# Cross-attention and quantised feed-forward: heads interleaved over the partitions, the causal triangle cut by GpSimd, a table of its own for the first and the last turn

**Profile.** One profiled execution on the slowest core, in us unless ns is written; L12 is line 12 of the kernel. 1 busy time (PEld: TensorE's weight loads), 2 busy tenths in 40 slices (PEclk: granted clock), 3 DMA queues, 4 the chain that ended last, 5 costly groups with the idle time before them and its releaser, 6 DMA issues.

```text
span 1693.1 us, 24224 instructions
## 1 busy us (share of the span) xinstructions
PE 1498.7 (89%) x9104; PEld 715.6 (42%) x9104; DVE 1264.9 (75%) x2335; ACT 905.8 (53%) x1192; POOL 215.2 (13%) x284
## 2 busy tenths in 40 slices
PE   4799999999999999974899999999999601999997
PEld 2244454554545454431444444444444200444443
DVE  4788999999999989863755556389998988454441
ACT  3355556565656555541333333399969987443340
POOL 3211232323333323122000000000000000000000
PEclk9799999999999999996899999999999855999999
DMA  5222223333333322223544553477752589253442
GB/s 192 81 64 71 78 87 99 103 88 113 88 100 92 100 69 74 84 89 144 211 153 160 212 190 135 174 280 291 287 199 118 190 320 364 81 211 137 161 162 93
DMA packets 96389, 251.69 MB, mean 149 GB/s; under 512 B 13328, under 2 KB 38160, under 8 KB 92816
## 3 DMA queue, kind: packets, MB, share of 16 engines
q1 hardware_dynamic: 96272, 250.14, 42.4%
HBM read 139.73 MB, written 84.93 MB: 133 GB/s over the span
## 4 chain that ended last, share of the span: by engine, by line
PE 40%; issue 7%; ACT 4%; DVE 1%; DMA 0%; SPq 0%; POOL 0%; POOLq 0%; ACTq 0%; DVEq 0%
PE f_bank L806 24%; PE f_bank L1455 14%; ACT f_gq L1089 2%; ACT f_stage L1069 1%; PE f_bank L1420 1%; ACT f_size L1096 1%; DMA f_res<-scratch_x 0%; ACT f_sig L1082 0%; DVE f_res L1396 0%; DVE f_gq L1321 0%; DVE f_xp L1215 0%; DVE f_oi L1379 0%; DVE f_xi L1209 0%; ACT f_xp L1056 0%; DVE f_peak_u L1251 0%
## 5 line engine op out<-in xcount | busy, mean ns | idle before, releaser
L1455 PE MATMUL f_bank<-f_w_up_down,f_op 128*128 128x512 f16 x1152 | 250.2, 380 | 95.0 <-DVE f_op L1389 95.0
L567 DVE CUSTOM_DVE_ANT_0 a_sc<-a_sc,a_causal 128x512 f32<-128x512 f32 (+3 forms) x512 | 239.6, 514 | 40.5 <-PE a_sc L676 38.8
L806 PE MATMUL f_bank<-f_xp,f_w_gate 128*128 128x512 f16 x1152 | 255.7, 383 | 6.9 <-DVE f_xp L1215 6.9
L806 PE MATMUL f_bank<-f_xp,f_w_up_down 128*128 128x512 f16 x1152 | 249.8, 379 | 4.6 <-ACT f_stage L1069 4.6
L485 ACT ACTIVATE a_pt<-a_sct 128x512 f32<-128x512 f32 x320 | 179.8, 592 | 111.9 <-PE a_sct L700 111.3
L1069 ACT ACTIVATE f_stage<-f_bank 128x512 f32<-128x512 f32 x192 | 108.1, 593 | 200.9 <-PE f_bank L806 187.5
L1455 PEld LDWEIGHTS f_bank<-f_w_up_down,f_op 128*128 128x128 f16 x1152 | 112.9, 98 | 232.3 <-issue 97.4
L806 PEld LDWEIGHTS f_bank<-f_xp,f_w_gate 128*128 128x128 f16 x1152 | 113.4, 99 | 142.5 <-issue 10.2
L806 PEld LDWEIGHTS f_bank<-f_xp,f_w_up_down 128*128 128x128 f16 x1152 | 112.3, 98 | 142.0 <-ACT f_stage L1069 5.9
L408 POOL TENSOR_TENSOR a_rot<-a_rot,a_sin 128x512 f32<-128x512 f32 x64 | 90.9, 1426 | 370.7 <-DVE a_rot L545 370.7
L676 PE MATMUL a_sc<-a_ks,a_qs 96*128 96x512 f16 (+3 forms) x512 | 122.4, 305 | 8.1 <-DVE a_mx L567 7.3
(11 more groups left out here) (151 smaller groups left out, 2259.0 us busy)
## 6 DMA issues: line engine op xcount, KB each, us to landing
f_u<-scratch_u_raw SPq DMA_DIRECT2D x62, 768.0 KB, 5.8
scratch_g_raw<-f_stage SPq DMA_DIRECT2D x32, 768.0 KB, 3.3
f_raw<-scratch_g_raw SPq DMA_DIRECT2D x32, 768.0 KB, 4.9
scratch_u_raw<-f_stage SPq DMA_DIRECT2D x32, 768.0 KB, 3.6
a_ks<-a_qkp SPq DMA_DIRECT2D x192, 64.0 KB, 2.0
a_qs<-a_qkp SPq DMA_DIRECT2D x192, 64.0 KB, 2.0
f_wraw<-in_wf SPq DMA_DIRECT2D x36, 256.0 KB, 4.5
a_xt<-in_x SPq DMA_DIRECT2D x8, 1024.0 KB, 6.2
```

What stands on the lines that cost most here:

```text
L567: last = dve.tensor_tensor_reduce(bank[:, col:col + w], bank[:, col:col + w], causal[:, S - w:], 1.0, LOWEST, ALU.add, ALU.max, accum_out= ...
L806: last = pe.matmul(bank, left(a, c), right(z, c), start=n == 0, stop=n == 3 * chunks - 1)
L1455: last = pe.matmul(bank[:, (i * ST + st) % 8].rearrange("p (r n) -> p r n", r=C), op[:, c, a, j, cols], w_down[:, rows_of, z, ic % C, :], ...
```

**Timings so far.**

- time, median of 3: 1697.01 us (1696.71 to 1697.42)
- profiled execution: 1694.99 us, span 1693.1 us
- PE busy: 1498.7 us (89%)
- DVE busy: 1264.9 us (75%)
- ACT busy: 905.8 us (53%)
- POOL busy: 215.2 us (13%)
- last work of the attention stage: 791 us

**Computes.**

```python
x = x + xattn(layernorm(x), ctx, ctx)      # x, ctx: (8, 512, 512) f32
x = x + ffn(layernorm(x))

def xattn(query, key, value):              # 16 heads of 32
    q, k, v = proj(query, Wq, bq), proj(key, Wk, bk), proj(value, Wv, bv)
    q = q * cos + rotate_half(q) * sin     # rotate_half: cat(-x2, x1)
    k = k * cos + rotate_half(k) * sin
    scores = where(causal, -inf, q @ k.T / sqrt(32))
    return (softmax(scores) @ v) @ Wo.T + bo

def ffn(x):                                # qdq16: quantise by the maximum over the whole tensor
    x = qdq16(x)
    up, gate = qdq16(x @ deq4(w_up).T), qdq16(x @ deq4(w_gate).T)
    gate = qdq16(gate * qdq_u16(sigmoid(gate)))
    return qdq16(gate * up) @ deq4(w_down).T
```

**Change tried.**

- Heads interleaved: a head's element d stands on partition 4d + j instead of 32j + d. The columns of the q and k weights, their biases and the tables of cosines and sines are laid out so, and the stacking DMAs read every fourth partition. rotate_half is then a swap of the upper and lower 64 partitions: ScalarE writes it with two half copies straight from PSUM, and the shuffle of VectorE goes.
- Triangle: the mask matmul behind each transposed block goes; after the exponential GpSimd sets the part under the diagonal to 0 in SBUF ("cut"), and "pv" waits for the cut.
- Tables: OPENING now holds all steps up to the middle of the first turn, CLOSING the last one and a half turns; TURN is reordered.
- The f32 identity comes by DMA instead of GpSimd; TensorE's first wait is for it alone. The stacking DMAs of the first turn are shared by the queues of SP and ACT.
- Feed-forward: the maximum of x over partitions by a transpose, a reduction and a matmul with ones; a GpSimd maximum over an unused column runs at the stage's start. One load of up values starts a tile earlier, gate loads ahead of x loads, the loads of w_down later.

```diff
-    return [*OPENING, *(step for step in turns if step not in OPENING)]
+    apart = {*OPENING, *CLOSING}
+    return [*OPENING, *(step for step in turns if step not in apart), *CLOSING]
...
+    elif kind == "cut":                                       # GpSimd
+        g, e = arg
+        u = EXP_UNITS[e]
+        starts = [col for _, _, col in heads_blocks(u // 5, True)[u % 5]]
+        step = (starts + [P])[1]
+        flat = pt[:].rearrange("p u c -> p (u c)")[:, u * S:u * S + len(starts) * step]
+        diagonal = flat.rearrange("p (k c) -> p k c", c=step)[:, :, 0:P] if step > P else flat
+        after(pool, s_exp, "ex", t, g, e)
+        pool.affine_select(out=diagonal, in_=diagonal, compare_op=ALU.is_ge, fill=0.0, base=0,
+                           pattern=[[0, 2]] * (len(starts) - 1) + [[1, P]], channel_multiplier=-1).then_inc(s_cut, 1)
...
     elif kind == "take":                                      # ScalarE
+        after(act, s_sum, "sum", *back(t, i, 2, 8))
+        for half in range(2):
+            there, here = (slice(h * P // 2, (h + 1) * P // 2) for h in (half, 1 - half))
+            act.activation(rot[there, (8 * t + i) % 2], bank_of("qk", t, i)[here, :], ACT.Identity,
+                           bias=bias[here, eo:eo + 1], scale=PROJ_DOWN * QK_UP).then_inc(s_rot, 1)
...
-    elif kind == "rot":                                       # VectorE
-        dve.stream_shuffle(rot[:, i % 2], tmp[:, i % 4],
-                           [(d + D // 2) % D for d in range(D)]).then_inc(s_rot, 1)
...
-    pe.matmul(bank[:, col:col + w], ks[0:MROWS, at_ring, j, tb * P:(tb + 1) * P],
-              qs[0:MROWS, at_ring, j, tb * P:S], start=True, stop=False)
-    last = pe.matmul(bank[:, col:col + P], identb[:], mask_t[:],
-                     start=False, stop=True)
+    last = pe.matmul(bank[:, col:col + w], ks[0:MROWS, at_ring, j, tb * P:(tb + 1) * P],
+                     qs[0:MROWS, at_ring, j, tb * P:S], start=True, stop=True)
...
     elif kind == "pv":
-        after(pe, s_exp, "ex", t, g, PV_AFTER[part])
+        after(pe, s_cut, "cut", t, g, PV_AFTER[part])
...
-    top_over_partitions(peak_x[:], X_READY, ())               # feed-forward, VectorE
-    sc.quantisation(X_MAX, None, X_S, X_INV)
+    dve.tensor_reduce(sc.col(TOP), peak_x[:], AXX, ALU.max).then_inc(s_ready, 1)
+    dve.memset(ones[:], 1.0).then_inc(s_xtop, 1)
+    dve.wait_ge(s_xpe, 1)
+    dve.tensor_reduce(xtop[:], bank[0:1, RING - 1, 0:P], AXX, ALU.max).then_inc(s_xtop, 1)
+    dve.wait_ge(s_xpe, 2)
+    sc.after(dve.tensor_scalar(sc.col(X_S), bank[:, RING - 2, 0:1], 1.0 / QMAX_A, TINY, ALU.mult, ALU.max))
+    sc.after(dve.reciprocal(sc.col(X_INV), sc.col(X_S)))
...
+    pe.wait_ge(s_ready, X_READY)                              # feed-forward, TensorE
+    pe.transpose(bank[0:1, RING - 1, 0:P], table[:, TOP:TOP + 1], ident[:]).then_inc(s_xpe, 1)
+    pe.wait_ge(s_xtop, 2)
+    pe.matmul(bank[:, RING - 2, 0:1], ones[:], xtop[:], start=True, stop=True).then_inc(s_xpe, 1)
...
-W_DOWN_AT = (-6, -3, 1)
+W_DOWN_AT = (0, 1, 2)
```

More of the change, by code:

```diff
@@ L135 @@
[L135 to L139, removed]
@@ L155 @@
[L155 to L159, removed]
+    ("scores", -2, 3, 6), ("take", -1, 6), ("qk", -1, 7), ("max", -2, 3, 6), ("exp", -2, 2, 1), ("ex", -2, 2, 0),
@@ new lines @@
+    ("cut", -2, 1, 8), ("scores", -2, 3, 7), ("stack", -1, 1), ("ex", -2, 2, 1), ("scores", -2, 3, 8),
+    ("high", -1, 4), ("sum", -1, 5), ("v", -1, 1), ("high", -1, 5), ("exp", -2, 2, 2), ("take", -1, 7),
+    ("max", -2, 3, 7), ("exp", -2, 2, 3), ("low", -1, 4), ("scores", -2, 3, 9), ("bias", -3, 1), ("ex", -2, 2, 2),
+    ("max", -2, 3, 8), ("v_take", -1, 1), ("low", -1, 5), ("cut", -2, 2, 0), ("ex", -2, 2, 3), ("ao_low", -3, 1),
+    ("max", -2, 3, 9), ("mp", -2, 3), ("scores", -1, 0, 0), ("pv", -2, 1, 1), ("scores", -1, 0, 1),
@@ new lines @@
+    ("exp", -2, 2, 4), ("ao_high", -3, 3), ("mul", -1, 6), ("ex", -2, 2, 4), ("exp", -2, 2, 5), ("cut", -2, 2, 1),
+    ("ao_low", -3, 2), ("cut", -2, 2, 2), ("cut", -2, 1, 9), ("ao_low", -3, 3), ("cut", -2, 2, 3), ("pv", -2, 1, 2),
+    ("cut", -2, 2, 4), ("rows", -2, 3), ("sum", -1, 6), ("max", -1, 0, 0), ("ex", -2, 2, 5), ("rows_take", -2, 3),
+    ("exp", -2, 2, 6), ("exp", -2, 2, 7), ("out", -3, 0), ("max", -1, 0, 1), ("add", -3, 0), ("ex", -2, 2, 6),
+    ("scores", -1, 0, 2), ("mul", -1, 7), ("v", -1, 2), ("ex", -2, 2, 7), ("scores", -1, 0, 3), ("high", -1, 6),
@@ new lines @@
+    ("rstd2", -3, 1), ("ex", -2, 3, 0), ("scores", -1, 0, 7), ("exp", -2, 3, 1), ("ex", -2, 3, 1), ("max", -1, 0, 6),
+    ("max", -1, 0, 7), ("cut", -2, 3, 0), ("cut", -2, 3, 1), ("v", -1, 3), ("nrm2", -3, 1), ("cut", -2, 2, 6),
+    ("scores", -1, 0, 8), ("xn2", -3, 0), ("top2", -3, 0), ("scores", -1, 0, 9), ("v_take", -1, 3), ("low", -1, 7),
+    ("xn2_take", -3, 0), ("out", -3, 2), ("x1_store", -3, 1), ("cut", -2, 2, 7), ("exp", -2, 3, 2),
+    ("max", -1, 0, 8), ("exp", -2, 3, 3), ("cut", -2, 2, 8), ("x", 0, 1), ("max", -1, 0, 9), ("ex", -2, 3, 2),
@@ new lines @@
+    ("bias", -3, 2), ("x_high", 0, 1), ("top2", -3, 1), ("scores", -1, 1, 0), ("cut", -2, 2, 9), ("pv", -2, 2, 1),
+    ("mp", -1, 0), ("add", -3, 2), ("max", -1, 1, 0), ("exp", -2, 3, 4), ("scores", -1, 1, 1), ("c_high", 0),
+    ("x_low", 0, 1), ("ex", -2, 3, 3), ("scores", -1, 1, 2), ("stack", -1, 3), ("cut", -2, 3, 2), ("ex", -2, 3, 4),
+    ("max", -1, 1, 1), ("pv", -2, 2, 2), ("scores", -1, 1, 3), ("max", -1, 1, 2), ("pv_take", -2, 2),
+    ("max", -1, 1, 3), ("rows", -1, 0), ("xn2", -3, 1), ("scores", -1, 1, 4), ("cut", -2, 3, 3), ("resid", -3, 3),
@@ new lines @@
+    ("exp", -2, 3, 5), ("exp", -2, 3, 6), ("scores", -1, 1, 5), ("cut", -2, 3, 4), ("rows_take", -1, 0),
+    ("xn2_take", -3, 1), ("max", -1, 1, 4), ("out", -3, 3), ("ex", -2, 3, 5), ("bias", -3, 3), ("cut", -2, 3, 5),
+    ("x", 0, 2), ("max", -1, 1, 5), ("ex", -2, 3, 6), ("rstd2", -3, 2), ("c_low", 0), ("x_high", 0, 2),
+    ("exp", -2, 3, 7), ("scores", -1, 1, 6), ("scores", -1, 1, 7), ("place", -1, 0), ("exp", -2, 3, 8),
+    ("xn2_store", -3, 0), ("add", -3, 3), ("pv", -2, 3, 0), ("cut", -2, 3, 6), ("ex", -2, 3, 7), ("ex", -2, 3, 8),
@@ new lines @@
+    ("take", 0, 0), ("exp", -1, 0, 4), ("qk", 0, 1), ("ex", -1, 0, 3), ("scores", -1, 2, 0), ("exp", -1, 0, 5),
+    ("xn2", -3, 2), ("cut", -1, 0, 0), ("ex", -1, 0, 4), ("ln", 1), ("mul", 0, 0), ("max", -1, 2, 0), ("sum", 0, 0),
+    ("scores", -1, 2, 1), ("rstd2", -3, 3), ("max", -1, 2, 1), ("spread", -2, 0), ("take", 0, 1), ("exp", -1, 0, 6),
+    ("ex", -1, 0, 5), ("scores", -1, 2, 2), ("qk", 0, 2), ("xn2_take", -3, 2), ("rows", -1, 1), ("cut", -1, 0, 1),
+    ("exp", -1, 0, 7), ("cut", -1, 0, 2), ("mul", 0, 1), ("xn2_store", -3, 1), ("high", 0, 0), ("ex", -1, 0, 6),
@@ new lines @@
+    ("max", -1, 2, 2), ("rows_take", -1, 1), ("scores", -1, 2, 3), ("max", -1, 2, 3), ("cut", -1, 0, 3),
+    ("pv", -1, 0, 0), ("load_c", 1), ("scores", -1, 2, 4), ("scores", -1, 2, 5), ("sum", 0, 1), ("take", 0, 2),
+    ("ex", -1, 0, 7), ("max", -1, 2, 4), ("cut", -1, 0, 4), ("exp", -1, 0, 8), ("ao_high", -2, 0), ("place", -1, 1),
+    ("mul", 0, 2), ("qk", 0, 3), ("low", 0, 0), ("nrm2", -3, 3), ("exp", -1, 1, 0), ("high", 0, 1), ("ex", -1, 0, 8),
+    ("cut", -1, 0, 5), ("ex", -1, 1, 0), ("cut", -1, 0, 6), ("scores", -1, 2, 6), ("low", 0, 1), ("x1_store", -3, 2),
@@ new lines @@
+    ("cut", -1, 0, 7), ("exp", -1, 1, 1), ("max", -1, 2, 5), ("spread", -2, 1), ("qk", 0, 4), ("sum", 0, 2),
+    ("scores", -1, 2, 7), ("max", -1, 2, 6), ("ex", -1, 1, 1), ("exp", -1, 1, 2), ("exp", -1, 1, 3), ("take", 0, 3),
+    ("xn2_store", -3, 2), ("mul", 0, 3), ("ex", -1, 1, 2), ("pv", -1, 0, 1), ("ex", -1, 1, 3), ("exp", -1, 0, 9),
+    ("qk", 0, 5), ("sum", 0, 3), ("high", 0, 2), ("max", -1, 2, 7), ("ex", -1, 0, 9), ("spread", -2, 2),
+    ("take", 0, 4), ("scores", -1, 2, 8), ("exp", -1, 1, 4), ("scores", -1, 2, 9), ("top2", -3, 3), ("resid", -2, 0),
@@ new lines @@
+    ("take", 0, 5), ("ex", -1, 1, 4), ("stack", 0, 0), ("exp", -1, 1, 5), ("cut", -1, 1, 0), ("ex", -1, 1, 5),
+    ("xn2", -3, 3), ("cut", -1, 0, 8), ("cut", -1, 1, 1), ("cut", -1, 0, 9), ("cut", -1, 1, 2), ("pv", -1, 0, 2),
+    ("cut", -1, 1, 3), ("v", 0, 0), ("cut", -1, 1, 4), ("ao_low", -2, 0), ("max", -1, 2, 8), ("high", 0, 3),
+    ("x1_store", -3, 3), ("low", 0, 2), ("max", -1, 2, 9), ("mp", -1, 2), ("scores", -1, 3, 0), ("exp", -1, 1, 6),
+    ("xn2_take", -3, 3), ("max", -1, 3, 0), ("scores", -1, 3, 1), ("ao_high", -2, 1), ("rows", -1, 2),
@@ new lines @@
+    ("exp", -1, 1, 7), ("low", 0, 3), ("pv_take", -1, 0), ("v_take", 0, 0), ("rstd", 1), ("max", -1, 3, 1),
+    ("rows_take", -1, 2), ("scores", -1, 3, 2), ("pv", -1, 1, 0), ("xn2_store", -3, 3), ("place", -1, 2),
+    ("max", -1, 3, 2), ("mul", 0, 4), ("ex", -1, 1, 6), ("scores", -1, 3, 3), ("spread", -2, 3), ("exp", -1, 1, 8),
+    ("ex", -1, 1, 7), ("scores", -1, 3, 4), ("bias", -2, 0), ("cut", -1, 1, 5), ("ao_high", -2, 2), ("qk", 0, 6),
```

(143 more changed lines are left out.)

186 lines of the change are left out of this document (103 added, 83 removed), and 21 rows, old and new, of tables (CLOSING, TURN).

**Effect.** The edit saved 2.4% of the run time.

The changed kernel takes 1655.4 us (median of 4, 1653.15 to 1656.53) against 1697.22 us (1696.71 to 1697.96): a ratio of 0.9756, 95% interval [0.9744, 0.9767], 41.8 us less. The two profiled executions, 1656.53 and 1694.99 us, lie 38.5 us apart, so the traces account for a little less than the medians.

The account below looks back on a forecast made before the run. The prediction took TensorE to bound the attention turns, with VectorE close behind. Its savings, 50 (masks) + 4 (border) + 8 (start and tail) + 2 (feed-forward) = 64 us, gave 1633 us, between 1598 and 1666.

Parts of the forecast that it names:

- TensorE bounds the turns, VectorE close behind: Middle of the attention stage: TensorE, busy 99.92 us of 100, sets the time; VectorE is busy 94.58.
- 50 us of mask matmuls leave the path: Attention stage, TensorE: removing 512 mask matmuls, 95.4 us as a group, saves an estimated half, 50 us.
- The shuffles leave VectorE and it stays under the new turn: Attention turns: VectorE loses 64 shuffles of 750 ns, 48 us, about 6 us a turn, and does not bind.
- ScalarE takes 88 us of half copies, GpSimd 160 of cuts, and both fit: Attention turns: 128 half copies add about 11 us a turn to ScalarE, 320 cuts about 20 to GpSimd; both have room.
- a cut costs as much as that f32 select: Rival, attention turns: cuts need 94 us a turn, TensorE waits some 20 more a turn, about 1860 us; slower given 0.07.
- 4 us at the border of the stages: Before the maximum over partitions: transpose, reduction and matmul take perhaps 2 us instead of a 7.83 us wait; 4 saved.
- 8 us at the start and in the tail: Start and tail, where TensorE is partly idle: new tables and the identity by DMA save perhaps 8 us together.
- 2 us from the reordered loads of the feed-forward stage: Feed-forward stage: the reorderings were counted as saving 2 us.

**Why the prediction was right in direction and too large.**

The forecast was 1633 us, between 1598 and 1666; measured were 1655.4, 41.8 us less where 64 were forecast. The main cause: TensorE no longer runs the 512 matmuls that added the triangle mask. With these alone put back into the changed kernel it took 1675.2 us, 20 us more, so they are about half of the gain. The other half came mostly from the ends of the attention stage. Without the closing table of steps the kernel took 1660.0 us; by the traces 4.9 us came at the border of the stages.

A turn is the time from one of the eight reciprocals of the softmax denominators to the next; the six middle turns are all but the last. They took 526.8 us before and 513.1 in the changed kernel. With the masks out of the old kernel and its shuffles shortened, in the old order of steps, they took 502.3, and that kernel 1664.0 us where the kernel before took 1695.5; with the masks out alone it gained 15 us, with the shuffles shortened alone 3. So the changed kernel made its gain with 10.8 us lost again in the middle turns, and where they went is open in part: not to GpSimd's cuts (517.7 us without them); ScalarE's half copies and the new order are left, which no run separates.

- "TensorE bounds the turns, VectorE close behind": right. TensorE was busy 526.4 of 526.8 us in the six middle turns, VectorE 494.2. How close was not drawn out: with the masks out alone VectorE was busy 96.8 us of 100, and TensorE stood 9.4 us in seven turns waiting for its maxima.
- "50 us of mask matmuls leave the path": the step that failed. Its size was half of the 95.4 us that the records of the group add up to, but these records run on under their successors. From one start to the next a mask took 0.06 us, and TensorE's busy time in seven turns fell by 25.4 us over 448 masks: 57 ns each, 29 us in all. It also took for granted that the whole price comes back as time. The 384 masks of the six middle turns were 22 us, these turns gained 13.7, and TensorE's idle time in them rose from 0.4 to 5.8 us.
- "The shuffles leave VectorE and it stays under the new turn": right, VectorE was busy 461.8 of 513.1 us in the six middle turns. The shuffles were no term of the sum. In the old kernel about half of what the masks brought needed them gone, 31.4 us together against 15 for the masks alone; what they brought in the changed kernel was not isolated.
- "ScalarE takes 88 us of half copies, GpSimd 160 of cuts, and both fit": right for GpSimd. The cuts took 138 us, and with them left out the kernel took 1656.6 us, no less. ScalarE had the time (the half copies took 682 ns each, 128 of them 87 us, and it was busy 364.9 of 513.1 us), but TensorE now waits 3.4 us in the middle turns for ScalarE's copy that frees the projection bank, a wait that the kernel before didn't have. The working set amounts per turn beside busy times per 100 us, while a turn was 88 us long; that changes no term of the sum.
- The rival "a cut costs as much as that f32 select", 2.34 us: it did not come, a cut took 376 or 494 ns. The 2.34 us were no price of a select, since that select ran beside a VectorE instruction with two SBUF inputs that ended within 0.2 us of it. At that price the cuts would have needed 94 us a turn beside GpSimd's own 25, some 30 us more than a turn of 88, not 20.
- "4 us at the border of the stages": 4.9. The scale of x now comes by way of TensorE, in 1.6 us (761.39 to 762.96). The chain before stood 7.83 us before GpSimd's maximum. Now not the weights, which the forecast named, but a transfer of x is the longest piece:

```profile
762.20 7.69 DMA f_xn<-scratch_xn2T
769.89 0.02 issue
769.92 1.30 DVE f_xi L1375
```

- "8 us at the start and in the tail": too small, and only partly by the means named. The last turn fell by 6.2 us and the tail by 4.5; without the closing table 5.1 and 1.8 of these are lost again. To the first reciprocal 8.2 us went, of which the first turn's 64 masks are 3.7 at 57 ns. The identity by DMA did not start TensorE earlier: its first transpose started at 23.52 us where it had been 21.99, since it waits for the normalised x. GpSimd's first step of that began at 18.09 us where it had been 16.87, after 10.89 us that the profile calls issue. TensorE idled nearly as long up to that reciprocal (39.4 us before, 38.4 after); the granted clock was higher, 0.97 against 0.89 over the first 60 us, a mix of its levels of 1.2 and 2.4 GHz, so matmuls ran slow for less of the time. A part of that is luck of the execution: in the profiled executions of the changed kernel and of it without the closing table, whose steps are the same up to there, the first reciprocal came at 162.8 and 158.5 us.
- "2 us from the reordered loads of the feed-forward stage": 0.8, from the first gate product to the end 878.88 and 878.08 us.

With these sizes the sum is 8.2 to the first reciprocal, 13.7 in the six middle turns, 6.2 in the last, 4.5 in the tail, 4.9 at the border and 0.8 in the feed-forward stage: 38.3 us, what the two traces differ by. Some 17 us of it stand in for the forecast 50 of the masks (13.7 and the 3.7 at the start), and some 15 for the forecast 8 of start and tail. That the second error made up for a part of the first is luck.
